# Value projection interleaved with the first score tiles, the product split moved ahead in two tiles, and sixteen shuffle transfers on one queue

### Which function is being tuned?

```python
# x (1354, 256), adj (1354, 1354), Wq/Wk/Wv (256, 2048), Wout (2048, 256), float32; 8 heads
q = (x @ Wq).reshape(h, n, d)
k = (x @ Wk).reshape(h, n, d)
v = (x @ Wv).reshape(h, n, d)
a = einsum('hnd,hmd->hnm', q, k) * d ** -0.5
a = a + adj + adj
a = where(adj == 0, -1000000.0, a)
a = softmax(a, axis=-1)
a = where(adj == 0, 0.0, a)
out = einsum('hnm,hmd->hnd', a, v).transpose(1, 0, 2).reshape(n, h * d)
result = layernorm(x + out @ Wout)
```

### Which lines change?

- The value projection is cut into 44 pieces of one PSUM bank each, with five buffers in a region that the sum over heads takes later. The first four of the eleven tiles come ahead of the first score tile; the others come behind score tiles 0 to 3, two, two, one and two. ScalarE copies the pieces out between its exponentials, and SyncE stores them piece by piece.
- The edge tiles are loaded from the start of the q and k projection on, so that the last is done with the last spill.
- In score tiles 2 and 10 of each head the split of the product (`product_high`, `product_low`) stands ahead of `high`, `low` and the normalisation.
- All sixteen transfers of a group are issued by GpSimd; before, SyncE issued eight of them. The splits of v and of the output weights move on GpSimd from tiles 2 to 4 of a head to tiles 4 and 5, ahead of the shuffle.
- At the end the last group is attended in two halves, and its splits stand ahead of the row statistics.

```diff
--- before.py
+++ after.py
@@ -41,14 +42,18 @@
 EPS = 1e-5
+V_FIRST = (0, 1, 2, 3)
+V_BEHIND = ((4, 5), (6, 7), (8,), (9, 10))
+V_PIECES = CG * TILES
+
+
 GROUPS = 5
 FIRST = tuple(2 * P * j for j in range(GROUPS))
 TOGETHER = (2, 2, 2, 2, 3)
 WIDE = tuple(SQ * t for t in TOGETHER)
 COLS = tuple(min(4 * w, N - f) for w, f in zip(WIDE, FIRST))
 MOST = max(COLS)
-SHUFFLE = 8 * 16
-SHUFFLE_LAST = 8 * 16
+SHUFFLE = 16 * 16
 def place(t):
@@ -118,6 +123,9 @@
     mv = keep.put("mv", [P, TILES, 2], FP32)
     std = keep.put("std", [P, TILES], FP32)
     rstd = keep.put("rstd", [P, TILES], FP32)
+    keep.again()
+    v_out = [keep.put(f"v_out{b}", [P, BANK], FP32) for b in range(V_BUFS)]
+    assert keep.next <= keep.start + 4 * DC * N
     r = Region(LANDS * C * D * 4)
...
@@ -296,6 +306,8 @@
                 sp.wait_ge(edge_ready, n + 1)
                 sp.dma_start(escr[t, :, :], edge[b][:, :]).then_inc(e_stored[b], 16)
+            for n in range(2):
+                load_edges(n)
             for part in range(PARTS):
                 for m, dc, cg, s, u in groups():
                     if cg == 0:
@@ -306,28 +318,26 @@
                         sp.wait_ge(set_free[s], part * USES + u + 1)
                     sp.dma_start((kscr, qscr)[m][:, dc, part * STEP * C:(part * STEP + step) * C],
                                  out_buf[buf][:, 0:step * C]).then_inc(spilled[buf], 16)
-                    n = part * 2 * DC + m * DC + dc - 4
-                    if n > 0:
-                        store_edges(n - 1)
+                    n = part * 2 * DC + m * DC + dc - 1
                     if n >= 0:
-                        load_edges(n)
-            n = SPILLS - 4
-            for t in range(TILES):
-                s = t % 2
+                        store_edges(n)
+                        if n + 2 < TILES:
+                            load_edges(n + 2)
+
+            def store_values(t):
                 rows = min(P, N - t * P)
-                sp.wait_ge(set_free[s], V_USE[t] + 1)
-                sp.dma_start(vscr[t * P * C:(t * P + rows) * C, :].rearrange("(p c) d -> p (c d)", c=C),
-                             v_out[s][0:rows, :]).then_inc(v_spilled[s], 16)
-                if t < TILES - n:
-                    store_edges(n + t - 1)
-                    load_edges(n + t)
-                if t == TILES - n:
-                    store_edges(TILES - 1)
-                if t == 2:
-                    spilled_all(sp)
-                    sp.dma_start(kraw[:, :, :], kscr[:, :, 0:N]).then_inc(k_loaded, 16)
-                    sp.wait_ge(pads_done, 2)
-                    sp.dma_start(qraw[:, :, 0:N], qscr[:, :, 0:N]).then_inc(q_loaded, 16)
+                to = vscr[t * P * C:(t * P + rows) * C, :].rearrange("(p c e) d -> p c (e d)", c=CG, e=C // CG)
+                for c, n in enumerate(v_pieces(t)):
+                    sp.wait_ge(v_free, n + 1)
+                    sp.dma_start(to[:, c, :], v_out[n % V_BUFS][0:rows, :]).then_inc(v_spilled[n % V_BUFS], 16)
+
+            store_values(0)
+            spilled_all(sp)
+            sp.dma_start(kraw[:, :, :], kscr[:, :, 0:N]).then_inc(k_loaded, 16)
+            sp.wait_ge(pads_done, 2)
+            sp.dma_start(qraw[:, :, 0:N], qscr[:, :, 0:N]).then_inc(q_loaded, 16)
+            for t in V_FIRST[1:]:
+                store_values(t)
             def load_values(h):
                 sp.dma_start(vraw[:, 0:TILES - 1, :],
@@ -340,25 +350,9 @@
                 sp.dma_start(wo_raw[:, :, :], wout[h * D:(h + 1) * D, :].rearrange("(c p) n -> p c n", p=P)
                              ).then_inc(wo_loaded, 16)
-            for s in range(2):
-                sp.wait_ge(v_spilled[s], 16 * (V_USE[TILES - 2 + (TILES + s) % 2] - PARTS * USES + 1))
+            values_spilled(sp, CG * 2)
             load_values(0)
             load_wout(0)
-
-            def shuffle(g):
-
-                j = g % GROUPS
-                src = turned[g % 2][:, 0:BLOCKS * WIDE[j]].rearrange("p (b w) -> p b w", w=WIDE[j])
-                dst = pt_lo_t[g % 2][:, :, :].bitcast(FP32)
-                sp.wait_ge(pt_clear, 2)
-                if g >= 2:
-                    sp.wait_ge(av_done, 2 * (g - 2) + 2)
-                for a in range(2):
-                    w = min(WIDE[j], COLS[j] - a * WIDE[j])
-                    for q in range(4):
-                        nb = len(range(q, BLOCKS, 4))
-                        sp.dma_start(dst[SQ * q:SQ * q + SQ, 0:nb, a * WIDE[j]:a * WIDE[j] + w],
-                                     src[SQ * a:SQ * a + SQ, q:BLOCKS:4, 0:w]).then_inc(moved[g % 2], 16)
             for b in range(EDGES):
                 sp.wait_ge(e_stored[b], 16 * len(range(b, TILES, EDGES)))
@@ -369,18 +363,20 @@
                     b, _ = edge_buf(i + EDGES)
                     sp.wait_ge(biased, i + 1)
                     sp.dma_start(edge[b][:, :], escr[(i + EDGES) % TILES, :, :]).then_inc(e_loaded[b], 16)
+                if i < len(V_BEHIND):
+                    for n in V_BEHIND[i]:
+                        store_values(n)
                 if t == 7 and h < H - 1:
                     sp.wait_ge(q_ready, TILES * (h + 1))
                     sp.dma_start(qraw[:, :, 0:N], qscr[:, :, (h + 1) * N:(h + 2) * N]).then_inc(q_loaded, 16)
-                if s == TOGETHER[j] - 1:
-                    sp.wait_ge(blocked, i + 1)
-                    shuffle(GROUPS * h + j)
                 if h < H - 1:
                     if t == 1:
                         sp.wait_ge(k_lo, 3 * (h + 1))
                         sp.dma_start(kraw[:, :, :], kscr[:, :, (h + 1) * N:(h + 2) * N]).then_inc(k_loaded, 16)
                     if t == 6:
                         sp.wait_ge(v_lo, 2 * (h + 1))
+                        if h == 0:
+                            values_spilled(sp, V_PIECES)
                         load_values(h + 1)
                     if t == 7:
                         sp.wait_ge(wo_ready, h + 1)
@@ -464,40 +460,42 @@
             split_q(0)
             split_q(1)
-            for s in range(2):
-                pool.wait_ge(v_spilled[s], 16 * (SET_ENDS[s] - PARTS * USES))
-                pool.wait_ge(set_full[s], SET_ENDS[s])
             pool.wait_ge(q_ready, 2)
-            for b in range(2):
-                nc.gpsimd.memset(pt_lo_t[b][3 * SQ:P, TILES - 1, :].bitcast(FP32), 0.0).then_inc(pt_clear, 1)
-            pool.wait_ge(pt_clear, 2)
-            def shuffle_last(g):
+            nc.gpsimd.memset(pt_lo_t[0][3 * SQ:P, TILES - 1, :].bitcast(FP32), 0.0).then_inc(pt_clear, 1)
+            pool.wait_ge(pt_clear, 1)
+
+            def shuffle(g):
                 h, j = g // GROUPS, g % GROUPS
                 src = turned[g % 2][:, 0:BLOCKS * WIDE[j]].rearrange("p (b w) -> p b w", w=WIDE[j])
                 dst = pt_lo_t[g % 2][:, :, :].bitcast(FP32)
                 pool.wait_ge(blocked, h * TILES + 2 * j + TOGETHER[j])
-                pool.wait_ge(pt_clear, 2)
+                pool.wait_ge(pt_clear, min(g, 1) + 1)
                 if g >= 2:
                     pool.wait_ge(av_done, 2 * (g - 2) + 2)
-                for a in (2, 3):
+                for a in range(4):
                     w = min(WIDE[j], COLS[j] - a * WIDE[j])
                     for q in range(4):
                         nb = len(range(q, BLOCKS, 4))
                         pool.dma_start(dst[SQ * q:SQ * q + SQ, 0:nb, a * WIDE[j]:a * WIDE[j] + w],
-                                       src[SQ * a:SQ * a + SQ, q:BLOCKS:4, 0:w]).then_inc(moved_last[g % 2], 16)
+                                       src[SQ * a:SQ * a + SQ, q:BLOCKS:4, 0:w]).then_inc(moved[g % 2], 16)
             for i in range(H * TILES):
                 h, t = i // TILES, i % TILES
+                if i == len(V_BEHIND):
+                    pool.wait_ge(v_full, V_PIECES)
+                    pool.wait_ge(q_ready, i + 2)
+                    nc.gpsimd.memset(pt_lo_t[1][3 * SQ:P, TILES - 1, :].bitcast(FP32), 0.0).then_inc(pt_clear, 1)
+                    pool.wait_ge(pt_clear, 2)
                 if i + 2 < H * TILES:
                     split_q(i + 2)
+                if t in (4, 5):
+                    split_v(h, t - 4)
+                if t == 5:
+                    split_wo(h)
                 if t % 2 == 0 and t < TILES - 1 and GROUPS * h + t // 2 > 0:
-                    shuffle_last(GROUPS * h + t // 2 - 1)
-                if t in (2, 3):
-                    split_v(h, t - 2)
-                if t == 4:
-                    split_wo(h)
-            shuffle_last(GROUPS * H - 1)
+                    shuffle(GROUPS * h + t // 2 - 1)
+            shuffle(GROUPS * H - 1)
         @block.scalar
         def _(act):
@@ -534,16 +532,22 @@
                     act.wait_ge(scored, TILES * h)
                 nc.scalar.activation(k2[0][:, :, n0:n1], kraw[:, :, n0:n1], ACT.Copy).then_inc(k_hi, 1)
-            spilled_all(act)
-            for t in range(TILES):
-                s, rows = t % 2, min(P, N - t * P)
```

(115 more changed lines are left out.)

### What did one profiled run look like?

One profiled execution on the slowest core, in us unless ns is written; L12 is line 12 of the kernel. 1 busy time (PEld: TensorE's weight loads), 2 busy tenths in 40 slices (PEclk: granted clock), 3 DMA queues, 4 the chain that ended last, 5 costly groups with the idle time before them and its releaser, 6 DMA issues.

```text
span 1020.4 us, 14541 instructions
## 1 busy us (share of the span) xinstructions
PE 933.6 (91%) x5588; PEld 849.6 (83%) x5588; DVE 603.9 (59%) x822; ACT 512.5 (50%) x557; POOL 410.7 (40%) x554
## 2 busy tenths in 40 slices
PE   6999997675999999999999999999999999999865
PEld 6999985554898898899889988988998899889855
DVE  5203232124667677767766776777677666767753
ACT  3333331244655646646556556475555565574520
POOL 0000000105843573566447534735673474348210
PEclk9999998798999999999999999999999999999987
DMA  8459987828897789878795977898788969858641
GB/s 301 200 191 327 301 293 240 341 112 229 206 250 202 193 206 244 182 219 225 183 250 136 247 220 187 202 254 175 222 221 188 253 136 251 209 137 187 126 72 54
DMA packets 172153, 213.58 MB, mean 209 GB/s; under 512 B 123762, under 2 KB 144800, under 8 KB 168682
## 3 DMA queue, kind: packets, MB, share of 16 engines
q1 hardware_dynamic: 157236, 184.02, 61.5%
q0 software_dynamic: 14848, 28.64, 15.0%
HBM read 110.70 MB, written 42.29 MB: 150 GB/s over the span
## 4 chain that ended last, share of the span: by engine, by line
PE 68%; DVE 12%; DMA 7%; issue 6%; ACT 3%; SPq 3%; POOL 2%; DVEq 0%; ACTq 0%; POOLq 0%
PE ps L865 28%; PE ps L844 26%; PE ps L878 7%; PE ps L818 5%; DMA edge<-in_adj 5%; SPq L292 2%; PE ps L829 2%; DVE k_lo L661 2%; DVE prob L673 2%; DVE absent L647 2%; DVE edge L650 2%; DMA v_spill<-v_out 2%; DVE pt_lo L703 1%; DVE o_lo L709 1%; DVE turned L695 1%
## 5 line engine op out<-in xcount | busy, mean ns | idle before, releaser
L865 PE MATMUL ps<-pt_hi,v_hi 128*128 128x256 f32 (+3 forms) x880 | 254.8, 290 | 3.8 <-DVE pt_lo L703 3.8
L865 PE MATMUL ps<-pt_hi,v_lo 128*128 128x256 f32 (+3 forms) x880 | 254.5, 289 | 0.0
L865 PE MATMUL ps<-pt_lo,v_hi 128*128 128x256 f32 (+3 forms) x880 | 254.3, 289 | 0.0
L553 ACT ACTIVATE prob<-prob,nmin 128x1354 f32<-128x1354 f32 x88 | 125.8, 1429 | 241.5 <-DVE nmin L673 241.5
L487 POOL DMA_DIRECT2D pt_lo<-turned x320 | 197.1, 624 | 82.7 <-DVE turned L695 54.1
L844 PE MATMUL ps<-k_hi,q_hi 128*128 128x512 f32 x528 | 198.2, 375 | 17.9 <-POOL q_lo L446 9.9
L844 PE MATMUL ps<-k_lo,q_hi 128*128 128x512 f32 x528 | 196.9, 373 | 0.0
L844 PE MATMUL ps<-k_hi,q_lo 128*128 128x512 f32 x528 | 195.6, 370 | 0.0
L865 PEld LDWEIGHTS ps<-pt_hi,v_hi 128*128 128x128 f32 (+1 forms) x880 | 167.3, 190 | 4.0 <-issue 4.0
L865 PEld LDWEIGHTS ps<-pt_lo,v_hi 128*128 128x128 f32 (+1 forms) x880 | 167.2, 190 | 0.0
L865 PEld LDWEIGHTS ps<-pt_hi,v_lo 128*128 128x128 f32 (+1 forms) x880 | 167.0, 190 | 0.0
(11 more groups left out here) (82 smaller groups left out, 1223.7 us busy)
## 6 DMA issues: line engine op xcount, KB each, us to landing
edge<-e_spill SPq DMA_DIRECT2D x85, 677.0 KB, 6.8
pt_lo<-turned SPq DMA_DIRECT2D x192, 88.0 KB, 3.6
pt_lo<-turned POOLq DMA_DIRECT2D x192, 88.0 KB, 4.5
kraw<-k_spill SPq DMA_DIRECT2D x8, 1354.0 KB, 7.4
qraw<-q_spill SPq DMA_DIRECT2D x8, 1354.0 KB, 12.9
v_spill<-v_out SPq DMA_DIRECT2D x10, 1024.0 KB, 4.8
vraw<-v_spill SPq DMA_DIRECT2D x8, 1280.0 KB
e_spill<-edge SPq DMA_DIRECT2D x11, 677.0 KB, 4.1
```

The lines of the kernel that those rows point to most:

```text
L553: nc.scalar.activation(prob[b][:, 0:N], prob[b][:, 0:N], ACT.Exp, bias=nmin[:, b:b + 1], scale=-1.0, accum_out=dsum[:, b:b + 1]).then_inc( ...
L865: last = nc.tensor.matmul(o_ps[:, d, 0:c], v2[a][0:rows, k, d * P:(d + 1) * P], p, start=k == 0 and n == 0, stop=k == TILES - 1 and n == 2)
```

### How long did it take before?

| what | value |
|---|---|
| time, median of 3 runs | 1024.63 us (1022.61 to 1024.82) |
| time of the profiled execution | 1022.16 us |
| its span | 1020.4 us |
| busy: PE, DVE, ACT, POOL | 933.6, 603.9, 512.5, 410.7 us |
| PE busy from 160 to 280 us | 87.1 of 120 us |
| PE busy from 300 to 900 us | 577.7 of 600 us |
| PE busy from 960 us to the end | 36.8 us |
| start of the first score tile, of score tile 7 | 233.2, 273.9 us |
| mean of one of the eight transfers that GpSimd issues for a group (L487) | 624 ns |

### Did it help?

Change in run time: +2.6%.

The changed kernel takes 1052.88 us (1044.13 to 1055.03) against 1024.72 us for the kernel before (1022.61 to 1026.38): a ratio of 1.0262, 95% interval 1.021 to 1.0314. It is slower. Its profiled execution took 1044.13 us, 8.8 us under the median, so sums read from its trace come out smaller than differences of medians.

The account below looks back on a forecast made before the run. From 300 us on TensorE was taken as the bound, busy 97% of the time, but not around the value projection. The sum 1024.6 - 20 - 24 - 4 + 23 gave about 999 us, between 975 and 1017.

Parts of the forecast that it names:

- the sixteen: GpSimd issuing all sixteen transfers: 9.7 us in place of 4.9, stalling TensorE some 2.9 us a head, 23 us in eight.
- The way to the other side: Later shuffles also hold back `high` and the query splits: another 4 us a head or 32 us, giving 1031 us; slower 0.10.
- The middle: Value projection, 160 to 280 us: value and score tiles follow without a pause, so score tile 7 starts 20 us earlier.
- The start of the first score tile: After the value projection: put at 233.2 us before the change, expected at about 180 us with edges prepared earlier.
- the tail: End of the kernel: attending the last group in halves saves about 4 us.
- The product move: Before two projections a head: splitting the product ahead of `high` and `low` saves about 24 of 32.3 us waiting for `o_lo`.

### Why was the prediction wrong?

**The main cause.** The time rose because all sixteen transfers of a group went to GpSimd, whose queue then carried them beside the other loads. With eight of them put back on SyncE and all else as changed, the kernel took 968.9 us instead of 1052.9: the sixteen cost 84.0 us. The rest of the change gained 55.6 us (1024.5 to 968.9), and the two make the loss of 28 us.

**The step that failed.** The prediction priced the sixteen at 23 us: issue time alone, 9.7 us a group in place of 4.9, charged once a head where the second half of v's split stands behind the shuffle. That wait, TensorE's for the low part of v, came nearly as forecast, 24.6 us in eight heads against 23 (2.7 us in seven of them, 5.5 us in the first). What the sum put at nothing is that the transfers also land later, and that the matmuls behind the new waits run slower. The last transfer of a head's last group took 11.5 us from its issue to land where it had taken 5.6 us; these are the rows of the transfer lists from 300 to 900 us, after and then before:

```profile
pt_lo<-turned POOLq DMA_DIRECT2D x5, 52.5 KB, 11.5
```

```profile
pt_lo<-turned POOLq DMA_DIRECT2D x7, 52.5 KB, 5.6
```

It is the smallest transfer of its group and the last issued: about 1774 KB (nine of 132.0, three of 120.0, three of 57.8, one of 52.5) go through one queue. They also met a load that had not been beside them. SyncE, rid of its eight, now issued the load of the next head's k amid the sixteen, and that load took 16.6 us where it had taken 7.6 us (after, then before):

```profile
kraw<-k_spill SPq DMA_DIRECT2D x5, 1354.0 KB, 16.6
```

```profile
kraw<-k_spill SPq DMA_DIRECT2D x6, 1354.0 KB, 7.6
```

Moving this load alone away from the sixteen gave 17.0 us (1035.9 us). The matmuls of `attend` after the change, kept apart by shape, show which group waits:

```profile
L888 PE MATMUL ps<-pt_hi,v_hi 128*128 128x256 f32 x640 | 187.2, 293 | 25.4 <-POOL v_lo L447 24.6 <-DVE pt_lo L713 0.8
...
L888 PE MATMUL ps<-pt_hi,v_hi 128*128 128x330 f32 x160 | 57.4, 359 | 47.9 <-DVE pt_lo L713 47.9
```

The shape with 330 columns is the last group of a head, three tiles wide: it has 47.9 of the 48.7 us of wait for `pt_lo`, the low part of the moved probabilities (7.0 us of it at the end of the kernel, where the kernel with eight transfers on SyncE waits 6.6 us too). When each of the sixteen issues moved half the bytes, the other half of the probabilities being left out, the kernel took 983.5 us and that wait was 10.1 us; with eight issues fewer at about the same bytes it took 955.5 us and the wait for `v_lo` was gone too. So 69.4 us went with half of the bytes and 28.0 us with half of the issues.

**The clock was not in the sum.** TensorE's work is the same 5588 matmuls, but they were busy for 942.8 us as changed and 922.9 us with eight transfers back on SyncE: 19.9 us of lower clock behind the waits (mean granted clock 0.95 against 1.00 from 300 to 900 us). With 60.3 us more of waiting for `pt_lo` and `v_lo` (73.3 against 13.0) and 5.3 us less of waiting in the value projection, that is 74.9 of the 75.0 us between the two profiled spans (the medians lie 84.0 us apart).

**The way to the other side was named.** The prediction's strongest counter-case was later shuffles that hold back `high`, 4 us a head, with 1031 us. The first half was right in kind: `high` waits for the transfers, and `pt_lo` comes behind it. The size was too small, because it too counted issue time and neither the later landing nor the clock; it got a chance of 0.10. It also named the query splits; after the change no matmul of a score tile waits for one.

**The middle was right and sized too low.** The forecast was 20 us by score tile 7 (counted from 0); it starts 30.4 us earlier, wait for `v_lo` included. The start of the first score tile was misread: 233.2 us is a piece of the chain that belongs to the third tile. The first matmuls of the score tiles (shortest, median and longest ns, first and last start) before and after:

```profile
L844 PE MATMUL ps<-k_hi,q_hi x528: 311/393/790, 218.1 to 959.1; 128*128 128x512 f32 x176
```

```profile
L867 PE MATMUL ps<-k_hi,q_hi x528: 311/392/471, 160.6 to 987.9; 128*128 128x512 f32 x176
```

It started at 218.1 us and now starts at 160.6, not at 180. The time of tile 7, on which the term rests, had been read rightly. With eight transfers back on SyncE and the product split in its old place the kernel took 988.2 us, so the middle, the edges, the v splits' place and the tail together give 36.3 us where 20 and 4 had been put down. In the traces before and after, the stretch behind the last score tile is 7.0 us shorter.

**The product move was right.** Put back in its old place, with eight transfers on SyncE, it cost 19.3 us (988.2 against 968.9); forecast 24. TensorE's waits for `o_lo`, the low part of the product, before projections fell from 32.3 us to 3.1 us.

**Measured terms.** -36.3 - 19.3 + 84.0 = +28.4 us, against +28.2 us measured. These are steps from one kernel to the next, from before to after, so that they add up is no test of them; in the kernel before, with nothing else changed, the sixteen cost 108 us and not 84.0. Both gains were there, and one term took them back one and a half times.

**What stays open.** The queue alone does not make the transfers late. With the edge reloads cut to 16 columns the last one still took 10.3 us (the kernel 1039.1 us), and with the load of the next head's k moved away 8.4 us (1035.9 us). But with the edge reloads cut, in the last head, which has no next k to load, it took 3.9 us and TensorE waited 0.2 us; the last group of the changed kernel, with no other load beside it, took 3.6 us. So either load beside the sixteen is enough, and the two were not taken away together in a whole run. How the DMA engines divide their time between queues was not measured. Leaving out half of the blocks also leaves out half of the pieces that the transfers consist of, so bytes and pieces are not told apart. Whether another queue would do better with all sixteen wasn't tried; SyncE took 8.4 to 9.1 us for its eight of that group before, GpSimd 4.9 us.

### What carries over to other kernels?

When transfers are moved to another issuer, price three things: the new issuer's time, the landing of the last transfer with the new queue's bytes ahead of it and the other loads beside it, and what stands behind the issues in that engine's order. Look also at what the engine that is rid of them issues earlier: here it was a load that ran into the transfers. On an engine that runs in order, a wait that is removed at one place can return under another name, so the sum of the waits says more than one of them. A gap in a TensorE-bound stretch can cost more than its length: here 30 matmuls took 6.09 us behind a wait of 6.6 us, where the same 30 took 4.56 us before.

### What did the runs show of the hardware?

- Sixteen transfers on one queue: the last of a head's last group landed in 11.5 us beside the edge reloads and the load of k, in 8.4 us with that load moved away, in 10.3 us with the edge reloads cut, and in 3.9 us with neither (seen once; the kernel's last group, after the change, took 3.6 us). With eight on each of two queues, the edge reloads beside them and the load of k behind them, it was 5.7 us. The Trainium skill (DMA: Bandwidth & Descriptors, Rules for kernel authors) says that spreading transfers over issuing engines doesn't help bandwidth and only saves issue time. The runs here say nothing of bandwidth, but more than issue time was saved: splitting the sixteen gained 84.0 us, 17.0 us of which the later load of k gives alone, and halving the bytes with the sixteen issues kept gained 69.4 us.
- VectorE's denominator, one column per partition, took 3.23 us in score tile 5 of a head with eight transfers on SyncE, where its median was 0.22 us; it ended when GpSimd's split of v did. The rows of VectorE and GpSimd from the timeline of that kernel:

```profile
601.37 3.23 DVE L711 SCALAR_TENSOR_TENSOR den<-eabs,nabs,dsum 128x1 f32<-128x1 f32 x1 [0.32 <-ACT eabs L577]
```

```profile
601.10 3.48 POOL L465 TENSOR_TENSOR v_lo<-vraw,v_hi 128x1536 fp32r<-128x1536 f32 x1
```

  The Trainium skill (SBUF — State Buffer, section on two separate sides) says that a VectorE operation with two inputs in SBUF and a GpSimd operation that reads SBUF contend for a shared port pair, which the one that starts first holds for its whole instruction while the other is blocked; the two rows agree, with 601.10 + 3.48 = 604.58 us and 601.37 + 3.23 = 604.60 us. It cost nothing here: with this split on VectorE the kernel took 968.7 us, against 968.9 us.
